# Starting the expert units of both MoE layers before the last batch of tokens is routed

**Profiler page.** The page is one execution under the profiler, slowest core; times in us unless marked ns, Lnnn a source line. Parts: engine busy times, 40 slices in busy tenths (PEclk is TensorE's granted clock), DMA queues, the critical chain, the costliest instruction groups (busy, mean ns, idle before and its releaser), DMA issues. The chain is left out here.

```text
span 1220.3 us, 39283 instructions
## 1 busy us (share of the span) xinstructions
PE 1047.4 (86%) x15577; PEld 986.5 (81%) x15577; DVE 965.0 (79%) x2080; ACT 750.4 (61%) x1403; POOL 390.3 (32%) x415
## 2 busy tenths in 40 slices
PE   4289999999999999891799953989989865899996
PEld 4289999999999999891588842889989864788885
DVE  6499989998778997885678848666878675788887
ACT  3376676877786889451466636755665533566653
POOL 2451111110100007066766640000063626666610
PEclk9999999999999999995899985989999996899998
DMA  7479747786147615555332206569889822332141
GB/s 267 169 280 352 276 186 286 280 323 235 46 161 263 227 46 167 198 198 183 97 115 77 78 20 212 197 240 384 326 343 333 338 87 79 113 82 81 53 157 53
DMA packets 61453, 232.16 MB, mean 190 GB/s; under 512 B 11744, under 2 KB 24208, under 8 KB 40412
## 3 DMA queue, kind: packets, MB, share of 16 engines
q1 hardware_dynamic: 52188, 212.72, 48.1%
q0 software_dynamic: 9088, 16.94, 4.1%
HBM read 206.09 MB, written 25.35 MB: 190 GB/s over the span
## 5 line engine op out<-in xcount | busy, mean ns | idle before, releaser
L1366 PE MATMUL banks<-rowops,bytes 128*128 128x130 f16 (+1 forms) x8192 | 474.9, 220 | 33.2 <-DVE bytes L1477 33.2
L1366 PEld LDWEIGHTS banks<-rowops,bytes 128*128 128x128 fp8e4 x8192 | 472.5, 97 | 34.7 <-issue 27.3
L1250 ACT ACTIVATE pos<-f1g,col_steep 128x512 fp8e4<-128x512 f32 x512 | 321.2, 712 | 52.6 <-DVE bytes L1471 51.1
L2049 PE MATMUL banksb<-row_bytes,ah 128*128 128x129 f16 x1536 | 145.3, 226 | 9.8 <-DVE al L1907 9.7
L2049 PE MATMUL banksb<-row_bytes,al 128*128 128x129 f16 x768 | 140.8, 223 | 0.0
L763 ACT ACTIVATE ah<-banksb,b1b 128x256 f32<-128x256 f32 x220 | 92.1, 470 | 70.6 <-PE banksb L863 70.6
L2049 PEld LDWEIGHTS banksb<-row_bytes,ah 128*128 128x128 f16 x1536 | 123.8, 100 | 12.0 <-DVE al L1907 11.1
L1199 POOL TENSOR_TENSOR vd<-wide,col_wd 128x512 f32<-128x512 f32 x16 | 20.8, 1301 | 232.7 <-DVE wide L1525 186.2
L879 PE MATMUL banksb<-weights,row_bytes 128*128 (+1 forms) x880 | 94.5, 223 | 0.0
L487 POOL DMA_INDIRECT y_tok<-rowops,adj x78 | 80.4, 1030 | 43.1 <-ACT rowops L776 28.3
L763 ACT ACTIVATE rowops<-banks,b1a 128x256 f32<-128x256 f32 x156 | 65.2, 470 | 46.6 <-PE banks L863 46.6
(11 more groups left out here) (385 smaller groups left out, 1963.9 us busy)
## 6 DMA issues: line engine op xcount, KB each, us to landing
adj<-in_adj SPq DMA_DIRECT2D x70, 1024.0 KB, 5.4
x<-in_adj SPq DMA_DIRECT2D x26, 1024.0 KB, 6.8
wide<-in_adj SPq DMA_DIRECT2D x26, 1024.0 KB, 5.9
bytes<-in_adj SPq DMA_DIRECT2D x26, 1024.0 KB, 5.5
more_columns<-in_adj SPq DMA_DIRECT2D x12, 1024.0 KB
adj<-x_rows SPq DMA_DIRECT2D x39, 130.0 KB, 2.2
row_bytes<-x_rows SPq DMA_DIRECT2D x39, 130.0 KB, 2.2
wfb<-in_L_ffn_W SPq DMA_DIRECT2D x18, 256.0 KB, 6.3
```

The lines of the kernel that those rows point to most:

```text
L1250: ins = nc.scalar.activation(pos[:, n % 2, i, :], f1g[:, kg % 2, :], ACT.Sigmoid, bias=steep[:, jt:jt + 1], scale=STEEP, saturate=False)
L1366: mm = nc.tensor.matmul(sums_of(kg, t, o), m[:, n % RING, j, t * P:(t + 1) * P], operand(k, q, j, o, h), start=first, stop=last, skip_grou ...
L2049: mm = nc.tensor.matmul(sums[g % 2][t], a[:, n % RING, j, t * P:(t + 1) * P], ry[:, q * CJ + j, h, :], start=False, stop=(q == NQ - 1 and ...
```

**Timings so far.**

- time, median of 3 runs: 1222.25 us (1222.0 to 1224.29)
- the profiled execution's own time: 1222.07 us
- its span: 1220.3 us
- PE busy: 1047.4 us (86%)
- DVE busy: 965.0 us (79%)
- ACT busy: 750.4 us (61%)
- POOL busy: 390.3 us (32%)

**Task.**

```python
x = x + L0_gnn(layernorm(x), h0, a, temp, adj)            # masked softmax over 4096 x 4096, applied twice
x = x + L0_ffn(layernorm(x))                              # top 2 of 8 experts, 128 -> 512 -> 128, exact gelu
x = x + L1_gnn(layernorm(x), adj, kernel, bias, beta)     # scale * (adj @ x + beta * x) @ kernel + bias
x = x + L1_ffn(layernorm(x))                              # shared expert + top 2 of 8 experts
def ffn(x):                                               # both layers, without the shared expert
    top_w, top_i = top_k(x @ Wg + bg, 2); top_w = softmax(top_w)
    return sum(w_dense[:, e] * (gelu(x @ W1[e] + b1[e]) @ W2[e] + b2[e]) for e in range(8))
```

**Modification.** In the first MoE layer the table is made in three steps: units 0 to 8 after two batches, 9 to 16 after three, the rest after four. Units start right behind the attention; the routing of batch 3 is put between them, and GpSimd scatters the results of units 0 to 7 ahead of batch 3's rows. Batch 3's normalisation moves from VectorE to ScalarE there. In the second layer eight dense units run first, batch 3's routing goes between units, and eight dense units stay last; GpSimd's order there is the same as before (four batches, then units). The f16 rounding of a dense unit's hidden values moves from VectorE to ScalarE. The additions of returned rows in the second layer are gathered in the last four dense units. `n` counts jobs, `u` routed units.

```diff
+FEW = 9
...
+        self.lead = self.dense // 2
+        self.steps = ((0, FULL, NB2 - 1), (FULL, UNITS - FULL, NB2)) if shared else ((0, FEW, 2), (FEW, FULL - FEW, 3), (FULL, UNITS - FULL, NB2))
...
+    def unit(self, n):
+        return n - self.lead if 0 <= n - self.lead < UNITS else None
+    def tokens(self, n):
+        return n if n < self.lead else n - UNITS
...
     def sp_unit(self, sp, u):
-        if u == 0:
-            for i in range(NB2 - 1):
-                after(sp, self.s_in[i], 2 * BT * 16)
-            after(sp, self.s_tab, 1)
+        for k, (lo, _, batches) in enumerate(self.steps):
+            if u == lo:
+                for i in range(self.steps[k - 1][2] if k else 0, batches):
+                    after(sp, self.s_in[i], 2 * BT * 16)
+                after(sp, self.s_tab, k + 1)
...
-    def sp_units(self, sp):
-        for u in range(UNITS):
+    def sp_units(self, sp, u0, u1):
+        for u in range(u0, u1):
             self.sp_unit(sp, u)
-            if u == XR:
+            if u == FULL - 1:
                 self.sp_pads(sp)
...
+    def a_parts(self, act, v):
+        after(act, self.s_ge, v + 1)
+        if v >= 4:
+            after(act, self.s_y, v - 3)
+        self.core.nc.scalar.activation(self.hh[:, v % 4, :], self.h32[:, v % 4, :], ACT.Copy, scale=HS).then_inc(self.s_hha.sem, 1)
...
     # first layer: SP
+                sp.wait_ge(s_m2, NB * NQ)
+                moe.sp_units(sp, 0, XR)
                 sp.wait_ge(s_pe, NB * NQ)
                 sp.wait_ge(s_num, NB)
...
-                moe.sp_units(sp)
+                moe.sp_units(sp, XR, UNITS)
     # first layer: GpSimd
-                for i in range(1, NB2):
-                    moe.pool_scatter(pool, i)
-                for u in range(UNITS):
+                moe.pool_scatter(pool, 1)
+                moe.pool_scatter(pool, 2)
+                for u in range(8):
+                    moe.pool_y(pool, u)
+                moe.pool_scatter(pool, LATE)
+                for u in range(8, UNITS):
                     moe.pool_y(pool, u)
     # first layer: TensorE
+                    if n == NB * NQ - 8:
+                        moe.p_totals(pe, 0)
...
-                moe.p_totals(pe, False)
-                moe.p_turn(pe, 3)
-                moe.p_logits(pe, 3)
-                moe.p_rank(pe, 3)
+                pe.wait_ge(s_num, NB - 1)
+                moe.p_begin(pe)
                 pe.wait_ge(s_num, NB)
-                moe.p_units(pe, 0, 2)
-                moe.p_totals(pe, True)
-                moe.p_units(pe, 2, moe.jobs)
+                moe.p_units(pe, 0, 1)
+                moe.p_totals(pe, 1)
+                moe.p_units(pe, 1, 3)
+                for j in range(TPG):
+                    moe.p_turn_pair(pe, j)
+                    moe.p_units(pe, 3 + j, 4 + j)
+                moe.p_logits(pe, LATE)
+                moe.p_units(pe, 7, 8)
+                moe.p_rank(pe, LATE)
+                moe.p_units(pe, 8, 11)
+                moe.p_totals(pe, 2)
+                moe.p_units(pe, 11, moe.jobs)
     # first layer: VectorE
+                    if n == NB * NQ - 5:
+                        moe.v_table(dve, 0)
...
                 sums(NB - 1)
+                moe.v_begin(dve)
                 add_pu(NG - 1)
-                moe.v_norm(dve, 3)
-                for a in range(2):
-                    moe.v_normalise(dve, 3, a)
-                for a in range(2):
-                    moe.v_lo(dve, 3, a)
-                moe.v_table(dve, False)
-                moe.v_choose(dve, 3)
-                moe.v_place(dve, 3)
-                moe.v_units(dve, 0, 4)
-                moe.v_table(dve, True)
-                moe.v_units(dve, 4, moe.jobs)
+                moe.v_norm(dve, LATE)
+                moe.v_units(dve, 0, 1)
+                moe.v_lo(dve, LATE, 0)
+                moe.v_lo(dve, LATE, 1)
+                moe.v_units(dve, 1, 2)
+                moe.v_table(dve, 1)
+                moe.v_units(dve, 2, 7)
+                moe.v_choose(dve, LATE)
+                moe.v_units(dve, 7, 9)
+                moe.v_place(dve, LATE)
+                moe.v_units(dve, 9, 12)
+                moe.v_table(dve, 2)
+                moe.v_units(dve, 12, moe.jobs)
     # second layer: additions, and VectorE (TensorE and ScalarE in the same order)
-    ADDS = {4: ((0, 0),), 5: ((0, 1),), 6: ((1, 0),), 7: ((1, 1),), 8: ((2, 0),), 9: ((2, 1),), 10: ((3, 0), (3, 1)),
-            11: ((4, 0), (4, 1)), 12: ((5, 0), (5, 1)), 13: ((6, 0), (6, 1), (7, 0), (7, 1))}
+    ADDS = {12: ((0, 0), (0, 1)), 13: ((1, 0), (1, 1)), 14: ((2, 0), (2, 1)),
+            15: tuple((g, k) for g in range(3, NG) for k in range(2))}
...
+                moe.v_table(dve, 0)
                 post(NG - 1)
-                moe.v_norm(dve, 3)
-                for a in range(2):
-                    moe.v_lo(dve, 3, a)
-                moe.v_table(dve, False)
-                moe.v_choose(dve, 3)
-                moe.v_place(dve, 3)
-                moe.v_units(dve, 0, 4)
-                moe.v_table(dve, True)
-                moe.v_units(dve, 4, moe.jobs, ADDS)
+                moe.v_begin(dve)
+                moe.v_units(dve, 0, 1)
+                moe.v_norm(dve, LATE)
+                moe.v_units(dve, 1, 2)
+                moe.v_lo(dve, LATE, 0)
+                moe.v_units(dve, 2, 3)
+                moe.v_lo(dve, LATE, 1)
+                moe.v_units(dve, 3, 7)
+                moe.v_choose(dve, LATE)
+                moe.v_units(dve, 7, 10)
+                moe.v_place(dve, LATE)
+                moe.v_units(dve, 10, 14)
+                moe.v_table(dve, 1)
+                moe.v_units(dve, 14, moe.jobs, ADDS)
```

More of the change, by code:

```diff
@@ L310, in __init__ @@
                                   for k in range(2))
-        self.totals = [banks[:, 1, 2, 2 * UW - R:2 * UW], route[:, 2 * BT * R:2 * BT * R + R]]
+        self.totals = [route[:, 2 * BT * R + k * R:2 * BT * R + (k + 1) * R] for k in range(3)]
+        self.turned_pair = route[:, UW:2 * UW].bitcast(F16).rearrange("p (h r) -> p h r", h=2)
+        self.turned_late = banks[:, 1, 2, :].bitcast(F16).rearrange("p (h r) -> p h r", h=2)
         E2, J2 = 2 * E, 2 * self.jobs
@@ L325, in __init__ @@
         self.s_slot, self.s_pay = sem("slots_ready", NB2), sem("payload_ready", NB2)
-        self.s_tot, self.s_tab = sem("totals_summed", 2), sem("tables_ready", 2)
+        self.s_tot, self.s_tab, self.s_read = (sem(f"{k}", len(self.steps)) for k in ("totals_summed", "tables_ready", "totals_read"))
+        self.s_hha = sem("dense_hidden_hi", 2 * self.dense)
         self.s_in = [sem(f"batch_scattered{i}", 2 * BT * 16) for i in range(NB2)]
@@ L561, in v_lo, with p_turn_late, a_turned_late, p_turn_pair @@
                                 ALU.subtract).then_inc(self.s_xl.sem, 1)
+    def p_turn_late(self, pe, a):
+        nc, n = self.core.nc, 2 * (NB2 - 1) + a
+        after(pe, self.s_xl, n + 1)
+        after(pe, self.s_xt, n)
+        for h in range(2):
+            for t in range(TPG):
+                mm = nc.tensor.transpose(self.turned_late[:, h, t * P:(t + 1) * P],
+                                         self.xr_of(NB2 - 1)[:, a * TPG + t, h * P:(h + 1) * P], self.core.id16[:, :])
+        mm.then_inc(self.s_rt.sem, 1)
+    def a_turned_late(self, act, a):
+        i = NB2 - 1
+        after(act, self.s_rt, 2 * i + a + 1)
+        self.core.nc.scalar.activation(self.xt[:, i % self.nxt, :, a * GW:(a + 1) * GW], self.turned_late,
+                                       ACT.Copy).then_inc(self.s_xt.sem, 1)
+    def p_turn_pair(self, pe, j):
+        nc, i = self.core.nc, NB2 - 1
+        after(pe, self.s_xl, 2 * i + j // 2 + 1)
+        after(pe, self.s_xt, 2 * i + j)
+        if j == 0:
+            after(pe, self.s_read, i - 1)
+        for h in range(2):
+            for t in range(UT):
+                mm = nc.tensor.transpose(self.turned_pair[:, h, t * P:(t + 1) * P],
+                                         self.xr_of(i)[:, j * UT + t, h * P:(h + 1) * P], self.core.id16[:, :])
+        mm.then_inc(self.s_rt.sem, 1)
+    def a_turned_pair(self, act, j):
+        i = NB2 - 1
+        after(act, self.s_rt, 2 * i + j + 1)
+        after(act, self.s_lg, i)
+        self.core.nc.scalar.activation(self.xt[:, 0, :, j * UW:(j + 1) * UW], self.turned_pair, ACT.Copy).then_inc(self.s_xt.sem, 1)
     def p_turn(self, pe, i):
@@ L591, in p_logits @@
             after(pe, self.s_placed, i)
-        after(pe, self.s_xt, 2 * i + 2)
+        for k, (_, _, batches) in enumerate(self.steps):
+            if batches == i:
+                after(pe, self.s_read, k + 1)
+        after(pe, self.s_xt, 2 * i + (2 if self.shared or i < NB2 - 1 else 4))
         for t in range(BT):
@@ L672, in v_place, with p_totals, v_table @@
         dve.sem_inc(self.s_pay.sem, 1)
[L674 to L678, removed]
+    def p_totals(self, pe, k):
+        nc, batches = self.core.nc, self.steps[k][2]
+        after(pe, self.s_placed, batches)
```

(128 more changed lines are left out.)

95 lines of the change are left out of this document (53 added, 42 removed).

**After the run.** Run time went up by 1.7%.

The changed kernel is slower: 1244.28 us, median of 4 runs (1240.02 to 1252.9), against 1223.27 us (1222.0 to 1226.79) for the kernel before in the same comparison. The ratio is 1.017 with a 95% interval of 1.0123 to 1.0217: slower beyond doubt, though the interval leaves open whether by more than 2%. The profiled execution took 1245.83 us, its span is 1244.1 us.

What follows compares the result with a forecast made beforehand. TensorE was taken as bound by a chain through other engines ahead of each layer's units, and full once units flow. Of 53 us to be had, 53 - 12 - 14 - 5 = 22 remain, plus about 3: 1197 us, range 1184 to 1212.

Steps and rivals of the forecast that it cites:

- The way it could go wrong: GpSimd's late batch 3 stops each layer's units over 20 us and VectorE's table delays the attention: about 1230 us, chance 0.07.
- 14 us of stops for both layers together: Price of GpSimd's batch 3 scatter: TensorE stalls 8 us at layer 1's unit 16, perhaps 6 us at layer 2's unit 8.
- The earlier start: Units were to start about 22 us earlier in each layer, behind the attention and the aggregation.
- some 9 us of waits for the second table: TensorE's idle time for the second table, 4.6 and 4.5 us in the two layers, counted within the 53 us to be had.
- Batch 3's choice, place and tables now share VectorE with the units ... 6 us in each layer: Batch 3's routing on VectorE, which units leave 0.6 us each, was to put 6 us on each layer's path.
- the moved f16 rounding: Rounding moved off VectorE was, together with the first units' higher clock, to give about 3 us back.
- I expect a stall of 8 us there: Layer 1: unit 16 must wait for unit 8's result, scattered behind batch 3 on GpSimd; 8 us.
- Perhaps 6 us: Layer 2: unit 8 waits for batch 3 and unit 0's results on GpSimd; a stall of perhaps 6 us.
- The higher clock of the first units gives about 3 us back: TensorE's first units were to run at a higher clock, giving about 3 us back together with the moved f16 rounding.
- Some 5 us more of tail: Layer 2's end: ten additions of 0.69 us left behind the last dense unit, some 5 us more tail than before.
- the sum: The forecast's total: 53 - 12 - 14 - 5 = 22 us gained, about 3 us more from rounding and clock.

**Why the prediction was wrong.**

Forecast were 1197 us; measured were 1244 us, 1.7% slower than before instead of 2% faster. The way it could go wrong was named, a late batch on GpSimd that stops the units of each layer for over 20 us together with a later end of the attention, and given 7% and about 1230 us; the stops for rows came to 16.9 and 22.0 us, and the time went beyond that too.

**The main cause.** A unit is 256 rows of one expert's tokens; its rows lie in a ring of eight places, so that a unit can be loaded only when the result of the unit eight before it has been scattered by GpSimd. The routing of the last batch of tokens (batch 3) was put between the units, and every engine runs its program in order, so each of its steps now waits behind units. Its slots come 58 us behind the attention's end in layer 1 and 55 us behind the aggregation's end in layer 2, where it was 20 and 21 us before. GpSimd's program has this batch ahead of results that are ready long before; it stands (5.8 us in layer 1, 35.3 us in layer 2), scatters for 23 us, and meanwhile the ring of eight units gets no place back. TensorE stops for rows, 8.5 and 5.1 us at units 16 and 17 of layer 1 and 19.4 us at unit 8 of layer 2, and from its restart the rest of the units take the 3.2 us each that they took before. Moving this routing two units forward in both layers, with no work taken away (and two results fewer ahead of the batch on GpSimd in layer 1, so that it could follow), made the kernel 9.9 us faster (1234.4 us). The forecast priced the batch's scatter with 14 us of stops for both layers together, 8 at unit 16 and 6 at unit 8, and asked of neither when the slots would come; the stops at units 16, 17 and 8 are 32.9 us. The run with the earlier routing shows this cause for 9.9 of the 21.0 us lost; what is left lies in the attention's later end, in layer 1's slower units and in the tail, told below. Holding back four more results in layer 1 made it 19.8 us slower (1264.1 us). Letting six results pass the batch in layer 2 changed nothing that can be measured (1248.5 us), since the batch then started 15 us later: the queue is full of needed work either way, and it is the batch's lateness that has to go.

**The earlier start was right.** The forecast had units start 22 us earlier in each layer. Against the end of the matrix stage before them, the first product of a unit comes 4.6 us instead of 31.8 us behind the attention, and 0 instead of 27.4 us behind the aggregation, there of a dense unit (the shared expert's); the first routed unit of layer 2 now comes 37.8 us behind it (1048.1 us). But of the some 9 us of waits for the second table that the forecast counted as won, only layer 2's went: in layer 1 TensorE still stands 4.3 us behind the second table and 4.5 us behind the third, where it stood 4.5 us behind the second before.

**"Batch 3's choice, place and tables now share VectorE with the units ... 6 us in each layer": the term that was mis-sized first.** TensorE waited 14.4 us in layer 1 for copies of turned rows on VectorE: 8.8 us behind the two tables, 4.3 us behind the attention's last rows and batch 3's normalisation, 1.3 us behind its choice and place. One table alone takes 5.6 us of a stream that had 0.6 us free per unit. In layer 2 the eight dense units, 3.0 us each behind the routed ones before, took 41 us with batch 3's turn and logits and the first routed unit's first product between them. TensorE is idle for 7.9 us of it, in three waits of 2.4, 0.7 and 4.8 us, and works in part at half clock behind them. The longest comes from the order of the programs again: ScalarE stands for batch 3's statistics from VectorE and normalises, and only then comes the gelu that TensorE needs (ScalarE's timeline, then PE's):

```profile
1024.56 1.65 ACT L546 ACTIVATE xsb<-x,shiftb,ln2b 128x128 f32<-128x128 f32 x4 [4.46 <-DVE shiftb L535]
...
1026.77 0.82 ACT L824 ACTIVATE ah<-banksb,b1b 128x256 f32<-128x256 f32 x2
```

```profile
1029.22 0.37 PE L954 MATMUL banksb<-b2sb,pick2b 2*128 2x128 f16 x2 [4.83 <-DVE ah L880]
```

Behind that stop TensorE itself is full, at a granted clock of 0.73 and then 1.00, though ScalarE (the fourth busy time) is nearly so:

```profile
1030.00:1040.00 10.00, 10.00 (x101) 8.23 (x99) 5.44 (x10) 9.16 (x21) 1.20 (x2) 0.73 0.36 101
1040.00:1050.00 10.00, 10.00 (x153) 8.77 (x151) 5.43 (x11) 9.36 (x19) 0.00 (x0) 1.00 0.08 23
```

This is read from the rows; no run changed it by itself. The forecast counted the moved f16 rounding as a gain. With the dense units all last again and the rounding still on ScalarE, layer 2 was 3.9 us shorter than before the change (218.6 us from the aggregation's end to the end, against 222.5, one profile each), so the rounding's move shows no loss as such.

**"I expect a stall of 8 us there" for unit 16 of layer 1** was the measured 8.5 us, in part by luck: batch 3's scatter was under way when the third table on VectorE held unit 15 back by 4.5 us, without which the stall would have been some 13 us (estimate from these two waits). The 5.1 us at unit 17 were missed: the padding rows that unit 17 needs are issued behind unit 16's rows. **"Perhaps 6 us" for unit 8 of layer 2** was 19.4 us. The forecast gives no time for the batch there; the ten units ahead of its place, eight dense and two routed, would take some 30 us at the 3.0 and 3.2 us they took before (estimate), and its slots came at 55 us.

**"The higher clock of the first units gives about 3 us back"** went the other way. Before, one long stop had little work in it that could run slowly. Now each of the five stops of 4.3 to 8.5 us is followed by unit work at half clock: in layer 1 the matmuls from the attention's end to the last unit are busy 142.0 us instead of 133.2, with 35.0 us idle instead of 34.6. PE's timeline of the changed kernel around two of the stops:

```profile
624.88 0.82 PE L943 MATMUL banks<-adj,kept 128*128 128x256 f16 x6
...
630.86 0.58 PE L932 MATMUL banks<-id,adj 128*128 128x128 f16 x4 [4.49 <-DVE adj L891]
631.45 1.46 PE L943 MATMUL banks<-adj,kept 128*128 128x256 f16 x6
...
634.42 1.49 PE L943 MATMUL banks<-adj,kept 128*128 128x256 f16 x6
...
645.19 0.61 PE L932 MATMUL banks<-id,adj 128*128 128x128 f16 x4 [8.46 <-DMA adj<-x_rows]
645.77 1.46 PE L943 MATMUL banks<-adj,kept 128*128 128x256 f16 x6
...
661.22 0.82 PE L943 MATMUL banks<-adj,kept 128*128 128x256 f16 x6
```

Six products take 0.82 us before the stops, 1.46 us behind each of the two, and 0.82 us again later. So layer 1's 9.2 us are, by these rows, hardly more idle time but slower work. The Trainium skill ("TensorE: Matmul & The Clock Gate", HAM oscillation) tells of a kernel whose matmuls start at half rate behind every wait for data. This trace agrees for the five stops, with 1.46 us against 0.82.

**"Some 5 us more of tail"**, VectorE's additions behind TensorE's last matmul, was 8.9 us. The reads of the returned rows are issued from 1215.2 us on, 17 us ahead of TensorE's last matmul, the first addition runs at 1224.9 us, and 8.0 us of VectorE's work is left when TensorE is done. With the sixteen dense units last and the additions spread as before, the kernel ended 3.0 us behind the last matmul; which of the two decides, the fewer units or the gathered additions, was not tried.

**What the sum left out.** The attention ends 5.8 us later; the forecast named this only as a way to go wrong and put nothing for it. Its last pieces now share VectorE with the first table and TensorE with the table's totals; with the old order of routing and units put back in this layer alone it ends at 550.7 us as before. Moving the totals one adjacency piece later took their wait of 3.5 us away, but the attention ended at 555.5 us, next to the 555.6 to 557.4 us of kernels without that move, which leaves VectorE's table as the likely reason, argued and not shown.

By stage the loss of 23.8 us in the profiled run is 5.8 us of attention, 9.2 us of layer 1's units, 2.4 us of layer 2's units and 8.9 us of tail, less 2.5 us in the aggregation. With the old order put back in the first layer alone the kernel took 9.2 us less (1235.1 us), in the second alone 12.6 us less (1231.7 us), together the whole loss within the spread of the runs.

**What to carry to other kernels.**

When the start of a pipeline is pulled ahead of a late input, look at when that input now arrives, not at how much earlier the first item starts: the end moved here, within 4 us, with the late input's arrival plus the items that still had to run behind it. In programs that engines run in order, each step of a chain that is put between other work waits for that work on every engine that it crosses; such a chain belongs as far forward as its data allow, and each queue should be checked for what stands behind the step that will have to wait. Price added work against the slack of the stream that it enters, in us per item, and count the idle time of the limiting engine before and after: if the sum stays, the hole has only moved.

**What the runs showed of the hardware that was not expected.**

Idle time of TensorE of the same length cost more in short pieces. In layer 1 the granted clock's mean over the stage is 0.89 before and 0.88 after with 34.6 and 35.0 us idle, yet the same matmuls were busy 8.8 us longer (142.0 us for 133.2). The lower of the clock's two levels fell on a nearly empty stretch before (3.19 us busy in 27 us at 0.57) and falls on full units now (31.9 us busy in 51 us at 0.77).
